# GpSimd's order changed for splits of h and for adds; ScalarE writes the high halves of h in attention batches

### What is the reference?

```python
def _L0_ffn_ref(x, sw1, sw2, sw3, ew1, ew2, ew3, rw, rb):
    shared = einsum('bth,hd->btd', silu(einsum('btd,dh->bth', x, sw1)) * einsum('btd,dh->bth', x, sw2), sw3)
    probs = softmax(einsum('btd,de->bte', x, rw) + rb, axis=-1)
    w, idx = top_k(probs, 2)
    w = w / sum(w, axis=-1, keepdims=True)
    gates = sum(w[..., None] * one_hot(idx, 8), axis=-2)
    h = silu(einsum('btd,edh->beth', x, ew1)) * einsum('btd,edh->beth', x, ew2)
    eout = einsum('beth,ehd->betd', h, ew3)
    return shared + einsum('betd,bte->btd', eout, gates)
x = x + _L0_xattn_ref(ctx_2048, _layernorm(x), L0_xattn_b, itok)
x = x + _L0_ffn_ref(_layernorm(x), sw1, sw2, sw3, ew1, ew2, ew3, rw, rb)
```

### What does the change do?

In the attention phase, `fh_hi` is written by ScalarE, after the row copies of steps 1, 2, 4 and 5, and GpSimd only writes `fh_lo`; its two last splits now stand ahead of the low part of `q_tok` and no longer behind it. In the expert phase, `add` no longer ends with a wait for its own DMAs. The wait for the previous tile's adds stands ahead of the next tile's adds. Gates and row numbers are taken from the rows by one copy (`meta`), the row numbers are cast to integers just before the adds, and ScalarE, which scales by the gates, waits itself for the adds that read the same output buffer.

```diff
--- before.py
+++ after.py
@@ -521,10 +521,6 @@
                 def split_h(hc):
                     if ffn:
                         f = b - 2
-                        hold(pool, passed_pool, fh_done, HC * f + hc + 1)
-                        if hc == 0:
-                            hold(pool, passed_pool, fy_done, J * f)
-                        g.tensor_copy(fh_hi[:, hc, :], fh[hc % 2][:]).then_inc(fh_hi_ready, 1)
                         hold(pool, passed_pool, fh_hi_ready, HC * f + hc + 1)
                         g.tensor_tensor(fh_lo[:, hc, :], fh[hc % 2][:], fh_hi[:, hc, :].bitcast(F32), ALU.subtract)\
                             .then_inc(fh_lo_ready, 1)
@@ -566,11 +562,12 @@
                     pool.wait_ge(qf_ready, J * (b + 3))
                     hold(pool, passed_pool, m_turned, QB * (b + 1))
                     g.memset(q_tok[p][:, :, :, C_MH:C_ML + 1].bitcast(F32), 0.0).then_inc(q_tok_ready, 1)
+                split_h(2)
+                split_h(3)
+                if nxt2:
                     pool.wait_ge(q_tok_ready, 4 * (b + 2) + 3)
                     g.tensor_tensor(part(q_tok[p], 2), q_heads[p], part(q_tok[p], 0).bitcast(F32), ALU.subtract).then_inc(q_tok_ready, 1)
 
-                split_h(2)
-                split_h(3)
                 if feed:
                     hold(pool, passed_pool, xnT_ready, b)
                     if not isinstance(b, int) or b > 1:
@@ -865,6 +862,10 @@
                         act.wait_ge(m_turned, QB * row + n + 1)
                         wait_for(act, st_done, 2 * (U * (row - 1) + 2 * n + 2))
                         a.copy(pairs(qm_rows, n), tp[:, 1, :]).then_inc(qm_rows_ready, 1)
+                    if ffn and s in (1, 2, 4, 5):
+                        hc = (1, 2, 4, 5).index(s)
+                        act.wait_ge(fh_done, HC * (b - 2) + hc + 1)
+                        a.copy(fh_hi[:, hc, :], fh[hc % 2][:]).then_inc(fh_hi_ready, 1)
                     if s == 0 and prev:
                         act.wait_ge(pv_done, G * b)
                         wait_for(act, o_turned, J * (b - 1))
@@ -1166,7 +1167,7 @@
         list_end, half_row, odd_base = sb("list_end", [P, 1]), sb("half_row", [P, E]), sb("odd_base", [P, 1])
         run_entry, run_entry_i = sb("run_entry", [P, 2]), sb("run_entry_i", [P, 2], I32)
         run_table = sb("run_table", [1, ROUTED, 2], I32)
-        idx, gate_of = two("idx", [P, TC], I32), two("gate_of", [P, TC])
+        idx, meta = two("idx", [P, TC], I32), two("meta", [P, TC, 2])
 
         rows = [rows0, sb("rows1", [P, TC, sh.ROW])]
         w_raw = [w_raw0, sb("w_raw1", [P, 3 * PART])]
@@ -1203,6 +1204,7 @@
 
         gate_step = sem("gate_step")
         run_ready, sums_zero, entries_ready, table_ready = map(sem, "run_ready sums_zero entries_ready table_ready".split())
+        idx_ready = sem("idx_ready")
         passed, passed_sp, meta_ready, added = sem("passed"), sem("passed_load"), sem("meta_ready"), sem("added")
         turned, x_hi_ready, x_lo_ready = sem("turned"), sem("x_hi_ready"), sem("x_lo_ready")
         up_done, silu_done, h_done, h_hi_ready, h_lo_ready = map(
@@ -1211,15 +1213,17 @@
         block = st.enter_context(nc.Block())
 
 
-        def added_by(n, part):
-
+        def added_by(n, part=None):
+
+            if isinstance(n, int):
+                part = 0 if n <= SINGLE else 1
             return 16 * (4 * n if part == 0 else 4 * SINGLE + 2 * (n - SINGLE))
         rows_of = lambda a, row, w=T: a[bass.ds(row, w), :].rearrange("(c p) d -> p c d", p=P)
 
         @block.sync
         def _(sp):
             def load(n, p, src, row, arrays, w=T):
-                row, used, read = sp.snap(row), sp.snap(n - 1), sp.snap(2 * (n - 1))
+                row, used, read = sp.snap(row), sp.snap(n - 1), sp.snap(n - 1)
                 hold(sp, passed_sp, turned, used)
                 wait_for(sp, meta_ready, read)
                 sp.dma_start(rows[p][:, 0:w // P, :], rows_of(src, row, w)).then_inc(rows_ld[p], 16)
@@ -1288,36 +1292,36 @@
                 g.tensor_tensor(w_lo[p][:, cols], w_raw[p][:, cols], w_hi[p][:, cols].bitcast(F32), ALU.subtract)\
                     .then_inc(w3_lo_ready, 1)
 
-            def meta(i, p, w):
-
-                c = w // P
+            def take_meta(i, p, w):
+
                 hold(pool, passed, rows_ld[p], 16 * i + 16)
-                g.tensor_copy(gate_of[p][:, 0:c], rows[p][:, 0:c, D]).then_inc(meta_ready, 1)
-                g.tensor_copy(idx[p][:, 0:c], rows[p][:, 0:c, TOKEN]).then_inc(meta_ready, 1)
-
-            def add(i, p, w, part):
+                g.tensor_copy(meta[p][:, 0:w // P, :], rows[p][:, 0:w // P, D:D + 2]).then_inc(meta_ready, 1)
+
+            def add(i, p, w, landed):
 
                 n, m = 2 * i + p, w // P // 2
+                hold(pool, passed, meta_ready, n + 1)
+                g.tensor_copy(idx[p][:, 0:2 * m], meta[p][:, 0:2 * m, 1]).then_inc(idx_ready, 1)
+                hold(pool, passed, added, landed)
                 for k in range(2):
                     hold(pool, passed, y_ready, 2 * n + k + 1)
                     if k == 0:
-                        hold(pool, passed, meta_ready, 2 * n + 2)
+                        hold(pool, passed, idx_ready, n + 1)
                     for c in range(m * k, m * k + m):
                         g.indirect_dma_start(out, bass.IndirectOffsetOnAxis(ap=idx[p][:, c:c + 1], axis=0),
                                              y_out[p][:, c, :], None, compute_op=ALU.add).then_inc(added, 16)
-                hold(pool, passed, added, added_by(n + 1, part))
 
             def tile(i, p, part, w_before=T, w3=False, w_after=T):
 
                 before, after = ((i - 1, 1), (i, 1)) if p == 0 else ((i, 0), (i + 1, 0))
-                add(*before, w_before, part)
+                add(*before, w_before, added_by(2 * i + p - 1, part))
                 if w3:
                     w3_part(*after)
                 if w_after:
-                    meta(*after, w_after)
-
-            meta(0, 0, T)
-            meta(0, 1, T)
+                    take_meta(*after, w_after)
+
+            take_meta(0, 0, T)
+            take_meta(0, 1, T)
             tile(0, 1, 0)
             with pool.Fori(1, SINGLE // 2 - 1) as i:
                 tile(i, 0, 0)
@@ -1330,7 +1334,8 @@
                 tile(i + 1, 0, 1, HALF, True, HALF)
             tile(LAST - 1, 1, 1, HALF, True, HALF)
             tile(LAST, 0, 1, HALF, w_after=None)
-            add(LAST, 0, HALF, 1)
+            add(LAST, 0, HALF, added_by(N - 1, 1))
+            pool.wait_ge(added, added_by(N, 1))
 
         @block.tensor
         def _(pe):
@@ -1427,15 +1432,17 @@
                 cols = slice(k * PART, (k + 1) * PART)
                 a.copy(w_hi[p][:, cols], w_raw[p][:, cols]).then_inc(w_hi_ready, 1)
 
-            def put(i, p, w):
+            def put(i, p, w, part=None):
+                landed = added_by(2 * i + p - 1, part)
                 n, m = 2 * i + p, w // P // 2
-                act.wait_ge(meta_ready, 2 * n + 2)
+                act.wait_ge(meta_ready, n + 1)
+                wait_for(act, added, landed)
                 for k in range(2):
                     act.wait_ge(y_done, 2 * n + k + 1)
                     for c in range(m):
                         at = m * k + c
                         last = a.activation(y_out[p][:, at, :], y[:, k, c * D:(c + 1) * D], ACT.Copy,
-                                            scale=gate_of[p][:, at:at + 1])
+                                            scale=meta[p][:, at, 0:1])
                     last.then_inc(y_ready, 1)
 
             def tile(i, p, w=T, w_before=T, w_after=T, first=False, final=False):
@@ -1455,7 +1462,7 @@
                             for k in range(2):
                                 w_part(*after, k)
                         if not first:
-                            put(*before, w_before)
+                            put(*before, w_before, 0 if w == T else 1)
                         if not final:
                             x_part(*after, w_after)
 
```

### What did one profiled run look like?

One profiled execution on the slowest core, in us unless ns is written; L12 is line 12 of the kernel. 1 busy time (PEld: TensorE's weight loads), 2 busy tenths in 40 slices (PEclk: granted clock), 3 DMA queues, 4 the chain that ended last, 5 costly groups with the idle time before them and its releaser, 6 DMA issues. The chain is left out here.

```text
span 1915.5 us, 40585 instructions
## 1 busy us (share of the span) xinstructions
PE 1676.3 (88%) x12580; PEld 1400.9 (73%) x12580; DVE 1221.1 (64%) x2911; ACT 980.6 (51%) x1814; POOL 948.9 (50%) x1352
## 2 busy tenths in 40 slices
PE   5988888988889888889888948999999999987776
PEld 3776677776677676677676636888888888877776
DVE  6867767767767757767767745556555655554443
ACT  4745545545545544545445624555555555554443
POOL 5345466465465465555456345443444444354445
PEclk9989989888988888988889968999999999998888
DMA  6213223223223223223223236666666666555553
GB/s 226 79 56 111 79 68 120 77 77 110 77 76 111 76 69 108 88 66 121 72 71 106 95 121 195 153 159 151 133 160 157 143 140 162 144 123 139 141 141 62
DMA packets 164489, 218.56 MB, mean 114 GB/s; under 512 B 12492, under 2 KB 123596, under 8 KB 164428
## 3 DMA queue, kind: packets, MB, share of 16 engines
q1 hardware_dynamic: 136684, 181.20, 29.7%
q0 software_dynamic: 27744, 36.59, 11.3%
HBM read 141.09 MB, written 76.66 MB: 114 GB/s over the span
## 5 line engine op out<-in xcount | busy, mean ns | idle before, releaser
L658 DVE TENSOR_REDUCE negm<-s_ps 128x2 f32<-128x512 f32 x512 | 328.9, 684 | 56.2 <-PE s_ps L909 52.6
L1306 POOL DMA_INDIRECT out_rows<-y_out,idx x150 | 235.9, 1573 | 235.6 <-ACT y_out L1437 191.7
L845 ACT ACTIVATE prob<-st_ps 128x512 f32<-128x512 f32 x512 | 279.9, 602 | 77.7 <-PE st_ps L921 69.1
L857 ACT CAST k_rows<-tp 128x512 fp32r<-128x512 f32 x128 | 75.4, 589 | 302.3 <-PE tp L895 302.3
L1501 DVE TENSOR_TENSOR w_lo<-w_raw,w_hi 128x1024 fp32r<-128x1024 f32 x118 | 159.9, 1364 | 74.0 <-ACT w_hi L1428 74.0
L1364 PE MATMUL gate<-x_hi,w_hi 128*128 128x512 f32 (+1 forms) x360 | 140.4, 390 | 58.4 <-DVE h_full L1509 55.0
L1384 PE MATMUL y<-w_hi,h_hi 128*128 128x256 f32 x600 | 170.3, 284 | 4.6 <-DVE h_lo L1513 4.6
L1384 PE MATMUL y<-w_lo,h_hi 128*128 128x256 f32 x600 | 169.7, 283 | 0.0
L1384 PE MATMUL y<-w_hi,h_lo 128*128 128x256 f32 x600 | 169.5, 283 | 0.0
L909 PE MATMUL s_ps<-k_rows,q_rows 64*128 64x256 f32 x1024 | 147.8, 341 | 22.4 <-DVE negm L658 19.4
L1446 ACT ACTIVATE act_g<-gate 128x512 f32<-128x512 f32 (+1 forms) x180 | 95.1, 528 | 137.8 <-PE up L1364 137.4
(11 more groups left out here) (212 smaller groups left out, 4635.7 us busy)
## 6 DMA issues: line engine op xcount, KB each, us to landing
w_raw<-in_L_ffn_ew SPq DMA_DIRECT2D x129, 512.0 KB, 5.1
slot_rows<-zeros SPq DMA_DIRECT2D x43, 516.0 KB, 9.5
stages<-xn_rows SPq DMA_DIRECT2D x64, 258.0 KB, 5.1
c_in<-in_ctx SPq DMA_DIRECT2D x32, 512.0 KB, 4.9
rows<-slot_rows SPq DMA_DIRECT2D x28, 516.0 KB, 3.7
xn_rows<-xn SPq DMA_DIRECT2D x32, 258.0 KB, 2.7
x_in<-in_x SPq DMA_DIRECT2D x32, 256.0 KB, 4.9
x_res<-in_x SPq DMA_DIRECT2D x32, 256.0 KB, 2.8
```

What stands on the lines that cost most here:

```text
L658: v.tensor_reduce(negm[:, j, mine], s_ps[:, a * HALF:(a + 1) * HALF].rearrange("p (h s) -> p h s", h=2), AX.X, ALU.max, negate=True).then_ ...
L845: a.activation(prob[:, s % 4, cols], st_ps[:, cols], ACT.Exp).then_inc(exp_done, 1)
L1306: g.indirect_dma_start(out, bass.IndirectOffsetOnAxis(ap=idx[p][:, c:c + 1], axis=0), y_out[p][:, c, :], None, compute_op=ALU.add).then_in ...
```

### What were the times without the change?

| what | value |
|---|---|
| median of 3 runs (lowest to highest) | 1929.21 us (1927.56 to 1933.32) |
| time of the profiled execution | 1917.36 us |
| its span | 1915.5 us |
| TensorE matmul (PE) busy, whole span | 1676.3 us (88%) |
| VectorE / ScalarE / GpSimd busy | 1221.1 / 980.6 / 948.9 us |
| stretch 700 to 1000 us (attention) | PE 263.24, DVE 211.24, ACT 148.00, POOL 161.32 us busy; PE clock 0.89 |
| stretch 1300 to 1600 us (tiles of 512) | PE 300.00, POOL 125.58 us busy; PE clock 1.00 |
| stretch 1737 to 1890 us (half tiles, ten of them) | PE 110.97, DVE 74.14, ACT 70.53, POOL 76.70 us busy; PE clock 0.83; DMA engines 0.51 busy |
| waits in 1737 to 1890 us | POOL `w_lo` for DMA `out_rows` 71.7 us in 10; PE `gate` for DVE `h_full` 42.3 us in 10 |
| waits in 400 to 1000 us | ACT `k_rows` for PE 158.9 us; DVE `logits` for PE 80.9 us; PE `ff` for POOL `fh_lo` 42.1 us |

### What was predicted before the run?

TensorE was taken to bound the attention phase and the tiles of 512 rows, GpSimd's loop the half tiles. Gains 55 + 10 + 53 = 118 us from 1929 gave about 1811, stated as 1815 us, range 1765 to 1868 (8 in 10).

### Faster or slower?

The edit saved 9.7% of the run time.

The changed kernel takes 1741.63 us (median of 4 runs, 1739.38 to 1742.81), the kernel before 1928.38 us in the same job; the ratio is 0.9027 (95% interval 0.9007 to 0.9048).

What follows compares the result with a forecast made beforehand.

Steps and rivals of the forecast that it cites:

- The step that TensorE's wait for the low halves goes: Attention phase: nearly all of TensorE's 69.0 us wait in ff_down for fh_lo goes, 55 us of it surviving as gain.
- 10 us more from its clock: Attention phase: TensorE's clock, at 0.89 and falling around the idle stretches, gives 10 us more.
- The tiles of 512 rows gain nothing: Expert phase, tiles of 512 rows: they keep TensorE 100% busy, so they gain nothing.
- The half tiles' term: Expert phase, half tiles: GpSimd's loop shortens, each tile going from 15.4 to 11.3 us, 53 us for 13 tiles.
- The rival, that ScalarE's new casts wait for VectorE with exponentials queued behind, and that the half tiles gain nothing: Attention phase: casts add 45 us, only 28 us of wait goes; half tiles gain nothing: 1946 us; slower side's chance 0.03.

### Why the prediction had the side right and the size wrong

The main cause of the measured outcome, 1741.63 us instead of 1928.38, is a stretch of TensorE's idle time in the attention batches that cost twice: 2.5 us of waiting per batch for the low half of the hidden chunks `fh`, and about 3 us more because TensorE ran at half its clock for some microseconds after it. With only GpSimd's two last splits moved ahead of the low part of `q_tok`, the kernel took 1762.59 us where the kernel before took 1919.63 us; that swap alone is the bulk of the gain. With the kernel before changed by nothing but 18 useless matmuls in each batch's wait, the time was 1855.09 us: 2.3 us less per batch, though the useless work was as long as the idle time that it replaced, because TensorE's own matmuls ran faster (29.6 us instead of 31.8). Of the clock's 3.1 us per batch this shows 2.2 as a cost of idling there; the other 0.9 no run shows apart.

- **The step that TensorE's wait for the low halves goes: right.** It went from 69.0 us to 0.0. The forecast that this is worth 55 us of TensorE's idle time was a little low. Per batch (mean of 20) the time fell from 36.0 to 30.5 us. TensorE was busy 88.4% of it before (530.18 of 600 us), which is 31.8 us, and 94.0% after (563.87 of 600), which is 28.7 us. So idle time fell by 4.2 - 1.8 = 2.4 us, or 66 us over 28 batches.
- **The term "10 us more from its clock" in the attention phase: this is the step that failed.** It measured 31.8 - 28.7 = 3.1 us per batch, 88 us over 28 batches (85 us less busy time over the whole first part of the span). I had the mechanism (the clock is at 0.89 and falls around the idle stretches) and gave it a token size. An upper bound could have been read from the rows: a mean clock of 0.89 with only the levels 0.50 and 1.00 means that TensorE is slow for 22% of the time, about 8 us of each batch's 36, and half of that, 4 us, comes back if the clock stays up throughout.
- **The tiles of 512 rows gain nothing: right.** 515 us before, 514.5 us after; TensorE is busy for 509 and 508 of them.
- **The half tiles' term was too large.** 53 us were forecast and 23.5 measured; a half tile was to go from 15.4 to 11.3 us and went from 15.7 to 13.7. The first half of the reasoning held: the landing of the adds left GpSimd's loop, and what GpSimd waits for now is ScalarE's outputs (80.9 us in 12 waits). What was missing is what the earlier subtraction meets. On GpSimd it now coincides with a subtraction of VectorE that TensorE depends on, which takes 3.70 us instead of 0.42; over the whole kernel that group of VectorE's is busy 148.7 us instead of 108.6. With the third weight's subtraction moved to VectorE, the group was at 107.9 us again, a half tile took 10.2 us instead of 13.7, and the kernel took 1701.44 us instead of 1741.63 (0.8855 of the kernel before in its own job, instead of 0.9027).
- **The rival, that ScalarE's new casts wait for VectorE with exponentials queued behind, and that the half tiles gain nothing: didn't happen.** ScalarE's casts waited for VectorE's `fh` 18.2 us in 500 us of the phase, and over the whole kernel TensorE waited 4.6 us for exponentials (`prob`), as before. The half tiles gained 23.5 us. But the new casts are of no use here: the kernel with the new order and without them took 1762.59 us, the one with both 1767.46. Alone, they took the kernel from 1919.63 to 1880.46 us, since they shortened GpSimd's late splits.

In the sum the terms were 55 + 10 + 53 = 118 us and measured 66 + 88 + 23.5 = 177.5 us, beside a difference of the two spans of 174.5 us; the 3 us too many come from taking 28 equal batches for the first part, which shrank by 150.5 us. The rest, up to the 187 us between the medians, is that the profiled run of the kernel before was one of its faster ones (1917.36 us).

The Trainium skill's page "SBUF — State Buffer", section "Who interferes with whom", says that a VectorE instruction with two inputs in SBUF contends with a GpSimd instruction that reads SBUF, and that the port pair they share is an exclusive lock. The rows agree that the two contend: `h_lo` has two such inputs and takes 3.70 us beside GpSimd's subtraction and 0.44 us without it. GpSimd's own takes longer too, 2.91 us where 2.38 us was its median before. Which of the two held the other up, and for how long, the rows don't show: `h_lo` is listed as starting 0.49 us earlier, and times on GpSimd are rough.

### What carries over to other kernels?

When TensorE is the bottleneck and the granted clock of a stretch is below 1.00, price an idle gap by the gap and by the slow stretch behind it: look at the windows after it, and take (1 - mean clock) of the stretch as the most that the clock can give back (4 us of a batch here, of which 3.1 came). An in-order engine's program is worth reading for calls that wait for a late input ahead of one whose input is early; moving two calls gave 8% here. And when a wait is taken out of an engine's loop, look at what its next instruction will now run beside.

### What did the runs show of the hardware?

- The clock's cost didn't follow the wait's length here. From 300 to 900 us the mean clock was 0.88 with TensorE's wait for the low halves at 2.5 us per batch, still 0.89 with it nearly halved to 1.3 us (ScalarE's casts alone), and 0.98 with it gone.
- Useless matmuls in a gap can keep the clock up: with 18 of them in each batch's gap, 504 in all, the clock was 0.98 from 300 to 500 us and 0.93 from 500 to 900 us, where it had been 0.88, and the kernel became 64.5 us faster. The Trainium skill's page "TensorE: Matmul & The Clock Gate", section "What's actually happening", says that the slow state is the default and that activity releases it; the run agrees.
- Two subtractions of 0.42 us (VectorE, 128x256) and 2.4 us (GpSimd, 128x1024, in the kernel before) took 3.70 and 2.91 us side by side; the issue of an indirect DMA (1.55 us) beside the first one left it at 0.44 us.
